# Splitting the product with the values of each key block into two pieces, in a hybrid attention block

### What is the reference?

```python
def _L0_attn_a_ref(x, Wq, bq, Wk, bk, Wv, bv, Wo, bo):   # DIM = 128, N_HEADS = 16, HEAD_DIM = 8
    q = (x @ Wq + bq).reshape(B, T, H, D).transpose(0, 2, 1, 3)
    k = x @ Wk + bk
    v = x @ Wv + bv
    q = apply_rope(q)
    k = apply_rope(k)
    att = jnp.einsum('bhqd,bkd->bhqk', q, k) / jnp.sqrt(jnp.float32(D))
    causal = jnp.tril(jnp.ones((T, T), dtype=bool))
    att = jnp.where(causal[None, None], att, jnp.float32(-jnp.inf))
    att = jax.nn.softmax(att, axis=-1)
    out = jnp.einsum('bhqk,bkd->bhqd', att, v)
    out = out.transpose(0, 2, 1, 3).reshape(B, T, C)
    return out @ Wo + bo

x = x + _L0_attn_a_ref(_layernorm(x, axis=-1), ...)
x = x + _L0_ffn_ref(_layernorm(x, axis=-1), ...)
x = x + _L0_attn_b_ref(_layernorm(x, axis=-1), ...)
x = x + _L0_ffn_ref(_layernorm(x, axis=-1), ...)
```

### What does the change do?

The product of a block is issued in two pieces, each of four matmuls over 256 of the 512 columns. The first piece stands after the fourth slot of the block that follows, the second right behind the scores of the slot after that. `pv_done` counts with the second piece. The row's sums are thus complete one place later, and the steps of "finish" move: ScalarE's copy from slot s + 3 to s + 6 of the next row, the other three by two or three slots. Rows' last blocks follow the same rule as the others now; before, their product stood between the scores and the side work of the fourth slot.

```diff
--- before.py
+++ after.py
@@ -156,7 +156,7 @@
         q = max(lo - 6, first_slot(i - Q_RING + 1) if i >= Q_RING else 0)
         put("q", (i,), [("A", q)])
         put("shift", (i,), [("A", s - max(2, 2 * lead(i) // 3))])
-        put("finish", (i - 1,), [("A", s + 3), ("A", min(s + 5, last)), ("A", min(s + 9, last)), ("A", min(s + 13, last))])
+        put("finish", (i - 1,), [("A", s + 6), ("A", min(s + 8, last)), ("A", min(s + 11, last)), ("A", min(s + 15, last))])
     put("finish", (NT - 1,), [("P", 0, 0, e) for e in (0, 1, 3, 5)])
     for g, first in ((1, 0), (2, 62), (3, 184)):
         steps = (0, 1, 3, 5, 6, 8, 9, 10, 11, 13) if g == 1 else (0, 3, 6, 8, 10, 13, 16, 19, 22, 25)
@@ -296,6 +296,7 @@
     MISC = Uses(misc_order())
     PAIR = Uses(pair_order(), 2)
     BASE = [i * (i + 1) // 2 for i in range(NT + 1)]
+    VALUES = [(i, j) for i in range(NT) for j in range(i + 1)]
     NORM, UPDATE = Uses(norm_order()), Uses(update_order())
     MAX_PLAN = max_plan()
     MX_BASE = [sum(len(max_units(a)) for a in range(i)) for i in range(NT + 1)]
@@ -1022,16 +1023,20 @@
                                          start=False, stop=True, skip_group_check=True)
                 last.then_inc(st_ready, 1)
 
-            def weigh_values(i, j):
+            def weigh_values(i, j, half):
 
                 n = st_n(i, HB * j)
-                pe.wait_ge(probs_ready, n + HB)
-                if j == 0 and i > 0:
-                    pe.wait_ge(o_copied, i)
+                if half == 0:
+                    pe.wait_ge(probs_ready, n + HB)
+                    if j == 0 and i > 0:
+                        pe.wait_ge(o_copied, i)
+                own = slice(GN // 2 * half, GN // 2 * half + GN // 2)
                 for c in range(HB):
-                    last = pe.matmul(bank(6)[32 * c:32 * c + 32, :], v_ones[:, j, :], probs[:, (n + c) % P_RING, :],
-                                     start=j == 0, stop=j == i, tile_position=(0, 32 * c), skip_group_check=True)
-                last.then_inc(pv_done, 1)
+                    last = pe.matmul(bank(6)[32 * c:32 * c + 32, own], v_ones[:, j, :], probs[:, (n + c) % P_RING, own],
+                                     start=j == 0 and half == 0, stop=True, tile_position=(0, 32 * c),
+                                     skip_group_check=True)
+                if half == 1:
+                    last.then_inc(pv_done, 1)
 
             def finish_a(i, step):
 
@@ -1130,14 +1135,17 @@
             for i in range(NT):
                 for slot in range(HB * (i + 1)):
                     scores(i, slot)
-                    if slot == HB - 1 and i > 0:
-                        weigh_values(i - 1, i - 1)
+                    n = st_n(i, slot)
+                    if n % HB == 0 and n >= 2 * HB:
+                        weigh_values(*VALUES[n // HB - 2], 1)
                     beside("A", st_n(i, slot))
                     for unit in MAX_PLAN[st_n(i, slot)]:
                         max_scores(*unit)
-                    if slot % HB == HB - 1 and slot >= HB:
-                        weigh_values(i, slot // HB - 1)
-            weigh_values(NT - 1, NT - 1)
+                    if n % HB == HB - 1 and n > HB:
+                        weigh_values(*VALUES[n // HB - 1], 0)
+            weigh_values(*VALUES[-2], 1)
+            for half in range(HALVES):
+                weigh_values(*VALUES[-1], half)
 
             def spread_weight(ps, g, e):
                 pe.matmul(ps, spread[:, e, :], rwT[:, GN * g:GN * g + GN], start=True, stop=True).then_inc(rb_ready, 1)
```

### What did one profiled run look like?

The page is one execution under the profiler, slowest core; times in us unless marked ns, Lnnn a source line. Parts: engine busy times, 40 slices in busy tenths (PEclk is TensorE's granted clock), DMA queues, the critical chain, the costliest instruction groups (busy, mean ns, idle before and its releaser), DMA issues.

```text
span 1297.9 us, 17706 instructions
## 1 busy us (share of the span) xinstructions
PE 1143.8 (88%) x6098; PEld 612.2 (47%) x6098; DVE 817.1 (63%) x2100; ACT 628.3 (48%) x1274; POOL 211.3 (16%) x306
## 2 busy tenths in 40 slices
PE   3888989988998889889999988988889999989996
PEld 2533323222222322226666655655555666656765
DVE  5768788878898899216445445765576544445433
ACT  1345456645576667862322246455433232245544
POOL 3310430043000000000000013424120000024333
PEclk9979689977899999999999989999999999989999
DMA  4000110000000000000000000000000000000000
GB/s 123 1 1 1 33 34 1 1 1 1 2 1 1 1 1 1 1 1 1 1 1 1 1 1 1 1 1 1 1 1 1 1 1 1 1 1 9 10 9 9
DMA packets 8761, 8.26 MB, mean 6 GB/s; under 512 B 1856, under 2 KB 6512, under 8 KB 8672
## 3 DMA queue, kind: packets, MB, share of 16 engines
q1 hardware_dynamic: 6944, 6.42, 1.7%
q0 software_dynamic: 288, 0.41, 0.1%
q10 hardware_dynamic: 1440, 0.30, 0.1%
HBM read 6.01 MB, written 1.05 MB: 5 GB/s over the span
## 4 chain that ended last, share of the span: by engine, by line
PE 66%; DVE 21%; ACT 8%; issue 4%; POOL 1%; DMA 0%; ACTq 0%; POOLq 0%; DVEq 0%
PE psum L1155 23%; DVE m_part L1402 10%; PE psum L1032 10%; PE psum L1237 6%; PE psum L1013 5%; PE psum L984 5%; PE psum L1192 4%; PE psum L935 3%; PE psum L1143 3%; PE psum L1227 3%; DVE fm L1628 2%; ACT probs L756 2%; ACT o_sb L876 2%; DVE xn L1314 1%; PE psum L991 1%
## 5 line engine op out<-in xcount | busy, mean ns | idle before, releaser
L1402 DVE TENSOR_REDUCE m_part<-psum 128x1 f32<-128x384 f32 (+4 forms) x620 | 345.2, 617 | 62.9 <-PE psum L984 44.5
L756 ACT ACTIVATE probs<-psum 128x512 f32<-128x512 f32 x544 | 294.6, 600 | 169.0 <-PE psum L1013 135.2
L984 PE MATMUL psum<-kT,after_q 56*128 56x128 bf16 (+3 forms) x832 | 200.1, 337 | 32.8 <-DVE m_part L1402 26.9
L1523 DVE TENSOR_TENSOR after_a<-psum,xnT 128x512 f32<-128x512 f32 x128 | 88.3, 691 | 179.9 <-PE psum L1143 179.2
L1013 PE MATMUL psum<-after_q,kT 59*128 59x512 bf16 x544 | 181.1, 413 | 16.4 <-ACT probs L756 14.9
L852 ACT ACTIVATE xs_halves<-after_a 128x512 fp32r<-128x512 f32 x128 | 81.0, 633 | 214.9 <-DVE after_a L1523 214.9
L1032 PE MATMUL psum<-probs,v_ones 128*32 128x512 f32 x1088 | 159.4, 661 | 0.0
L1237 PE MATMUL psum<-w_expert_o,aoT 128*128 128x512 f32 x384 | 121.0, 430 | 23.6 <-ACT after_q L892 8.0
L1155 PE MATMUL psum<-xs_halves,w_expert_q 128*128 128x512 f32 x384 | 124.7, 434 | 13.6 <-ACT xs_halves L852 10.8
L984 PEld LDWEIGHTS psum<-kT,after_q 56*128 56x128 bf16 x832 | 63.2, 101 | 133.0 <-DVE m_part L1402 110.4
L648 POOL TENSOR_TENSOR qkv<-o_sb,v_ones 128x512 f32<-128x512 f32 x32 | 41.1, 1285 | 496.9 <-ACT v_ones L876 496.9
(11 more groups left out here) (211 smaller groups left out, 1258.7 us busy)
## 6 DMA issues: line engine op xcount, KB each, us to landing
X<-in_L_attn_a_x_dram SPq DMA_DIRECT2D x4, 256.0 KB, 6.3
out_dram<-X SPq DMA_DIRECT2D x4, 256.0 KB, 2.3
w_u<-in_L_attn_b_W_U_dram POOLq DMA_DIRECT2D x1, 128.0 KB, 3.2
w_v<-in_L_attn_b_W_V_dram POOLq DMA_DIRECT2D x1, 128.0 KB, 6.2
w_qkv<-in_L_attn_a_Wq_dram ACTq DMA_DIRECT2D x1, 64.0 KB, 3.0
b_qkv<-in_L_attn_a_bq_dram ACTq DMA_DIRECT2D x1, 64.0 KB, 4.2
b_o<-in_L_attn_a_bo_dram ACTq DMA_DIRECT2D x1, 64.0 KB, 4.7
w_o<-in_L_attn_a_Wo_dram ACTq DMA_DIRECT2D x1, 64.0 KB, 3.8
```

The costliest lines, as they stand in the source:

```text
L756: act.activation(probs[:, n % P_RING, :], st_bank(n), ACT.Exp, scale=SCALE_A).then_inc(probs_ready, 1)
L984: last = pe.matmul(mx_bank(n)[:, w * a:w * a + w], qT[lo:lo + QK_ROWS, i % Q_RING, P * (j0 + a):P * (j0 + a) + P], kT[lo:lo + QK_ROWS, P * ...
L1402: dve.tensor_reduce(m_part[:, j0:j0 + nj, r, piece], mx_bank(n)[:, 0:nj * nk * P].rearrange("p (a b) -> p a b", a=nj), AX_X, ALU.max).then ...
L1523: dve.tensor_tensor(xs[:, k % XS_RING, :], weights, src, ALU.mult).then_inc(xs_ready, 1)
```

### What were the times without the change?

| | |
|---|---|
| median of 3 runs | 1290.45 us (1289.05 to 1295.14) |
| the profiled execution's own time | 1299.72 us |
| its span | 1297.9 us |
| TensorE busy | 1143.8 us (88%) |
| VectorE busy | 817.1 us (63%) |
| ScalarE busy | 628.3 us (48%) |
| TensorE's mean granted clock | 0.945 of full speed |

### What happened to the run time?

Change in run time: +5.1%.

The changed kernel takes 1357.45 us (median, 1355.37 to 1363.65) against 1292.8 us: ratio 1.0507, 95% interval 1.0454 to 1.0559, or 65 us. Some executions of a kernel take over 1.5% longer than its fastest one, and every ratio and interval in this document leaves those out. The profiled execution has a span of 1354.1 us, 56.2 us longer than before. The forecast was 1307 us, with 1324 as its upper end.

A forecast was written before the change was run, and what follows sets the result against it. No engine alone was taken to set the pace from about 65 to 560 us; VectorE and TensorE are nearly full and wait mutually. Terms 10 + 5 + 2 = +17 gave about 1307 us, range 1290 to 1324.

The forecast's parts named there:

- VectorE's gap: No max matmul is issued between the two pieces, so VectorE's gap grows from 1.2 to about 1.35 us.
- The start and drain of a second piece: In TensorE's product of each block, two bursts pay start and drain twice: 136 x 0.15 = 20 us.
- The existing idle time: From about 65 to 560 us, idle time already there takes up half of the 20 us, leaving +10.
- No earlier start for ScalarE: The exponential of the score between the pieces needs probs slots the second piece frees; no gain, no size given.
- The later steps of finish: Sums copied three exponentials later: up to 0.5 us wait in 15 rows, +5, and about 2 in short first rows.

### Why was the prediction wrong?

The direction was right and the size was not: a loss of 17 us was forecast and 65 us came. The steps that failed are the length of VectorE's gap, the share of the loss that idle time was to take up, and the price of the later steps of "finish" (the chain that turns, normalizes and projects a row's sums).

The main cause: the order of TensorE's queue around the pieces leaves VectorE, which takes the maxima, without work for longer, and its in-order queue also stands at the sums of a row that come late. Over the first stage its wait for scores grew from 44.0 to 77.3 us and its wait for the turned sums (at `den`, the first VectorE step on them) from 13.2 to 37.6 us. About 39 of the 65 us go with the two lone pieces around one score, and about 24 with the later steps of finish. It is the order, not the splitting: the two pieces back to back in the old place took as long as before (ratio 0.9992, 0.9948 to 1.0037), and the same two separate pieces truly half a block apart, with the steps of finish as before, took 1.7% less than before (ratio 0.9833, 0.976 to 0.9907).

Point by point:

- The start and drain of a second piece, put at 0.15 us a block and 20 us in all. Mis-sized. A lone piece holds TensorE 0.57 us, so two of them hold it 2 x 0.57 - 1.00 = 0.14 us longer than one product; that part was right. But 0.32 us also pass from the start of the matmul ahead of a product to the product, where 0.21 is usual. For two lone pieces that makes 2 x (0.57 + 0.10) - (1.00 + 0.10) = 0.24 us a block, some 33 us in all. Two adjacent pieces take 1.003 us against 0.998, so a boundary between pieces is free. And half a block apart, the same 0.24 us a block were hidden altogether.
- VectorE's gap, put at 1.2 to 1.35 us. This step failed most in the steady blocks. From the last maxima matmul ahead of the product to the first behind it, it grew from 1.32 to 1.78 us in the blocks looked at. Besides the 0.24 us, the score between the pieces lost its partner. Before, a score and a maxima matmul start within 0.01 us of each other and run side by side; alone, the score adds its own 0.22 us. Two lines of the kernel with both pieces back to back in the old place, where that order is kept, show the pair:

```profile
460.85 0.39 PE L1013 MATMUL psum<-after_q,kT 59*128 59x512 bf16 x1
460.85 0.55 PE L984 MATMUL psum<-kT,after_q 56*128 56x512 bf16 x2
```

The Trainium skill, "TensorE: Matmul & The Clock Gate", section "Part 3: Packing small matmuls — row/col tiling", says that matmuls in different row groups of the array run at the same time. By that rule, the trace agrees: the score reads 59 rows of one half, the maxima matmul 56 of the other, and both start at 460.85 us.

- The existing idle time was to take up half of those 20 us. Wrong in sign: the idle time was itself the result of such gaps, so a longer gap lengthened it. In rows 11 to 14 of the stage's rows of queries, at a clock of 0.99, VectorE's busy time stayed at 152 us while the rows grew from 174.1 to 195.8 us. With the second piece moved behind the maxima of its slot in 101 of 134 blocks, they took 181.0 us. VectorE's wait for scores in these rows was 11.2 us before, 28.1 after, 9.8 with that move, and 5.9 with the pieces half a block apart. That shows the gap as the cause of most of the loss in these rows, 14.8 of 21.7 us.
- No earlier start for ScalarE, whose exponential needs the slots of `probs` that the second piece frees. Right, and of little weight. In row 15, which has no maxima, the block grew as the wait says. Before, a product and the next product:

```profile
548.53 1.07 PE L1032 MATMUL psum<-probs,v_ones 128*32 128x512 f32 x8
550.92 1.07 PE L1032 MATMUL psum<-probs,v_ones 128*32 128x512 f32 x8
552.34 0.60 ACT L756 ACTIVATE probs<-psum 128x512 f32<-128x512 f32 x1 [0.33 <-PE psum L1013]
```

After, first pieces, and the exponential behind the second:

```profile
600.14 0.64 PE L1035 MATMUL psum<-probs,v_ones 128*32 128x256 f32 x8
602.76 0.64 PE L1035 MATMUL psum<-probs,v_ones 128*32 128x256 f32 x8
604.41 0.60 ACT L757 ACTIVATE probs<-psum 128x512 f32<-128x512 f32 x1 [0.56 <-PE psum L1035]
```

Blocks of 2.62 us instead of 2.39, and 1.65 us from a product's start to the exponential instead of 1.42. With twelve slots for the exponentials instead of eight, this wait went away in row 15 (43.2 to 37.0 us), and the whole kernel gained only some 6 us by the medians (about 1% by the ratios).

- The later steps of finish, put at 7 us, all of it waiting for the copy and crowding. The wait for the copy came out at 4.9 us against some 5, but partly by luck: fifteen waits of up to 0.5 us were expected, and eight came, the longest of 1.2 us. The rest of the step failed: the moved steps alone took 1.9% (0.7 to 3.0%, from two executions), about 24 us. They set the turning of the sums right behind a product; VectorE, in order, stands at `den` until it is done, while its banks of maxima wait. In the trace after, row 13:

```profile
492.30 0.64 PE L1035 MATMUL psum<-probs,v_ones 128*32 128x256 f32 x8 [0.57 <-ACT o_sb L761]
492.87 0.39 PE L1014 MATMUL psum<-after_q,kT 59*128 59x512 bf16 x1
493.19 0.64 PE L1035 MATMUL psum<-probs,v_ones 128*32 128x256 f32 x8
493.76 0.66 PE L936 MATMUL psum<-ident,o_sb 128*128 128x128 f32 x4
494.45 0.26 DVE L1429 RECIPROCAL den<-psum 128x16 f32<-128x16 f32 x1 [1.51 <-PE psum L936]
```

The wait for the copy (0.57 us), both pieces and the turning stand one behind the other, and VectorE waits 1.51 us at `den`. In rows 1 to 5, of two to six blocks, such a row end comes every few blocks; they hold 25.0 of the 56.7 us by which the traced stage grew. The plan of the maxima is laid around these steps and moved with them, in 56 of 544 slots; how much of the 24 us is that, no run shows.

What stays open. The 65 us are not divided exactly: the unsplit product in the late place with the late steps took 2.05% more (1.2 to 2.9%), the late steps alone 1.9%, so that about 39 us are left to the two lone pieces around one score; but putting the steps back as far as they can go in the changed kernel gave nothing (1354.9 us at best, and rows 11 to 14 took 197.9 us). The sums are then not copied when they are wanted, and TensorE waits 8.6 us for that, against 1.9 before; that this is the whole reason is not shown. With the second piece moved as well, the kernel took 4.3% more than before (3.4 to 5.2%), so the two causes overlap. How much of rows 1 to 5 is the lower clock (0.75 against 0.84) was not isolated; over the whole stage it was 0.91 before and after.

### What carries over to other kernels?

Where TensorE feeds two engines through small rings of banks, measure a change in its order by the longest stretch in which it starts nothing for the engine that is nearly full; splitting a long burst helped where work for that engine stood between the pieces (1.7% faster here), cost nothing where nothing stood between them, and hurt where only other work did (5.1% slower, together with the later steps). Check whether a matmul that is to fill the gap had a partner that ran beside it, as then it is no free filler. When a result comes one place later, look at every in-order queue that has a step on it, not only at the wait for the result itself: the copy was waited for 4.9 us, the step behind it 24 us more than before.

### What had not been expected of the hardware

- Sixteen matmuls of 256 columns, each with 32 output partitions, take 1.003 us, eight of 512 take 0.998: on this path a smaller matmul costs nothing when it stands next to its like.
- The granted clock differed between small changes of order; why is not shown. With the second piece behind the maxima, TensorE was granted 0.55 of full speed in row 15, so at the lower level of 1.2 GHz for most of it, after rows 11 to 14 at 1.00 in which it was busy 163.65 of 181.0 us; the changed kernel, whose same rows kept it busy 176.33 of 195.8 us at 0.99, went on at 1.00 in row 15. The fall made a block of row 15 3.94 us long instead of 2.62 and hid some 19 us of what the order had gained. A time alone would have undervalued that order; the clock by stage showed it.
- The clock column can be wrong. With the steps of finish put back it read 1.00 over rows 1 to 5, while the matmuls of the pieces took 634 ns up to 176 us, as at a granted clock of 0.50, and not the 380 ns of 1.00. The duration of a matmul of known size is a check on it.
